# A graph layer's gathers: released by landings at first, and with more of them free

**Profiler page.** One profiled execution on the slowest core, in us unless ns is written; L12 is line 12 of the kernel. 1 busy time (PEld: TensorE's weight loads), 2 busy tenths in 40 slices (PEclk: granted clock), 3 DMA queues, 4 the chain that ended last, 5 costly groups with the idle time before them and its releaser, 6 DMA issues.

```text
span 1441.8 us, 28115 instructions
## 1 busy us (share of the span) xinstructions
PE 1316.2 (91%) x9736; PEld 1064.3 (74%) x9736; DVE 1145.6 (79%) x2905; ACT 629.1 (44%) x1307; POOL 787.6 (55%) x820
## 2 busy tenths in 40 slices
PE   1117879999999999999999999999999999999998
PEld 1014758888888888878878878878878888788787
DVE  8896658888888888888887987887887887888740
ACT  6704143552553453453453354354354355255243
POOL 0067776656656655555555655655565555565400
PEclk9557989999999999999999999999999999999999
DMA  9331323133233233223323313313313313313300
GB/s 296 152 104 52 109 56 112 52 101 110 54 98 112 56 95 108 74 76 106 91 61 104 109 48 99 110 47 101 108 49 98 108 49 99 108 48 99 99 8 12
DMA packets 75737, 128.98 MB, mean 89 GB/s; under 512 B 18702, under 2 KB 57184, under 8 KB 70992
## 3 DMA queue, kind: packets, MB, share of 16 engines
q1 hardware_dynamic: 49470, 72.56, 15.3%
q0 software_dynamic: 25856, 53.00, 13.3%
q10 hardware_dynamic: 274, 1.60, 0.4%
HBM read 114.00 MB, written 13.10 MB: 88 GB/s over the span
## 4 chain that ended last, share of the span: by engine, by line
PE 78%; DVE 7%; DMA 5%; issue 5%; ACT 3%; POOL 2%; SPq 0%; DVEq 0%; POOLq 0%
PE banks L803 22%; PE banks L748 17%; PE banks L765 14%; PE banks L669 7%; PE banks L817 5%; PE banks L786 5%; DMA arena<-unit_codes 3%; PE banks L719 2%; POOL ring L598 2%; PE banks L775 2%; ACT arena L1000 2%; PE banks L778 1%; DMA xin<-in_x_dram 1%; DVE arena L1405 1%; DVE arena L1450 1%
## 5 line engine op out<-in xcount | busy, mean ns | idle before, releaser
L598 POOL DMA_INDIRECT ring<-h_table,idx_all x808 | 785.8, 973 | 570.9 <-issue 199.9
L803 PE MATMUL banks<-dense,w 128*128 128x256 f32 (+1 forms) x1568 | 416.7, 384 | 6.0 <-DMA ring<-h_table,idx_all 5.7
L1085 ACT CAST arena<-banks 128x512 f16<-128x512 f32 x600 | 328.2, 580 | 149.1 <-PE banks L748 143.9
L748 PE MATMUL banks<-xin,arena 128*128 128x256 f16 (+1 forms) x2352 | 327.9, 275 | 23.3 <-DVE arena L1450 18.7
L803 PEld LDWEIGHTS banks<-dense,w 128*128 128x128 f32 x1568 | 264.1, 191 | 41.9 <-ACT dense L1057 9.9
L748 PEld LDWEIGHTS banks<-xin,arena 128*128 128x128 f16 (+1 forms) x2352 | 220.2, 98 | 87.8 <-issue 28.3
L765 PE MATMUL banks<-arena 128*128 128x257 f16 x2352 | 268.0, 273 | 0.0
L765 PEld LDWEIGHTS banks<-arena 128*128 128x128 f16 x2352 | 226.8, 97 | 37.8 <-issue 3.5
L1461 DVE TENSOR_SCALAR arena<-node,qd 128x256 f16<-128x256 f16 x1176 | 239.6, 295 | 1.4 <-PE banks L765 1.3
L1450 DVE TENSOR_SCALAR arena<-arena,code_ptr 128x768 f16<-128x768 f16 (+1 forms) x384 | 155.4, 457 | 63.1 <-DMA arena<-unit_codes 37.8
L669 PE MATMUL banks<-ring,onehot 128*128 (+1 forms) x950 | 177.3, 277 | 4.7 <-issue 4.5
(11 more groups left out here) (126 smaller groups left out, 954.3 us busy)
## 6 DMA issues: line engine op xcount, KB each, us to landing
arena<-unit_codes SPq DMA_DIRECT2D x24, 1568.0 KB, 7.4
ring<-h_table,idx_all POOLq DMA_INDIRECT x808, 2.5
xin<-in_x_dram SPq DMA_DIRECT2D x6, 1024.0 KB, 18.5
h_table<-xin SPq DMA_DIRECT2D x6, 1024.0 KB, 4.1
tblk<-h_table SPq DMA_DIRECT2D x48, 128.0 KB
xblk<-in_x_dram SPq DMA_DIRECT2D x48, 128.0 KB
out_dram<-dense SPq DMA_DIRECT2D x48, 128.0 KB
w<-in_L_gnn_W_dram SPq DMA_DIRECT2D x1, 1024.0 KB, 7.8
```

Of the source, the lines that this page charges most:

```text
L598: nc.gpsimd.indirect_dma_start(out=ring_tiles[:, t % RING, 0:2 * D], out_offset=None, in_=table, in_offset=bass.IndirectOffsetOnAxis(ap=id ...
L748: mm = nc.tensor.matmul(to, wide_l[0:rows, piece % WSLOTS, k, j, :], tab[0:rows, 2 * g + j, :], start=(j == 0), stop=(j == 1))
L803: mm = nc.tensor.matmul(l3_ps[c][:, 0:w], w2[:, q, c * P:(c + 1) * P], h2T[:, q, 0:w], start=(q == 0), stop=(q == HC - 1))
L1085: nc.scalar.copy(unit_msgs[:, 2 * pr:2 * pr + wide_of, 0:2 * D], unit_ps[pr % 2][:, 0:wide_of * 2 * D].rearrange("p (g d) -> p g d", d=2 * ...
```

**Old kernel.**

| | before |
|---|---|
| time, median of 3 (lowest to highest) | 1441.22 us (1439.86 to 1441.87) |
| profiled execution: time, span | 1443.63 us, 1441.8 us |
| TensorE matmul busy | 1316.2 us, 91% |
| VectorE busy | 1145.6 us, 79% |
| GpSimd busy (nearly all gathers) | 787.6 us, 55% |
| ScalarE busy | 629.1 us, 44% |
| gathers (L598) | 808, 973 ns mean, 2.5 us median from issue to landing |

**Computes.**

```python
h = jnp.maximum(_layernorm(x, axis=-1), 0.0)
msgs = h[src]
agg = jax.ops.segment_sum(msgs, dst, num_segments=12500)
deg = jax.ops.segment_sum(jnp.ones((200000,)), dst, num_segments=12500)
agg = agg / jnp.maximum(deg, 1.0)[:, None]
g = jax.nn.relu(agg @ Wg + h @ Ws + bg)
g = jnp.tanh(g @ W1 + b1)          # 128 -> 512
g = jnp.tanh(g @ W2 + b2)          # 512 -> 512
out = x + (g @ W3 + b3)            # 512 -> 128
```

**Change tried.** One hold of the gathers after the sixth pair (for `qlT_ready`, the codes of unit 0) is taken out. The first 24 pairs instead of 14 need no hand-over. Every pair from the second to the 52nd waits until the last gather of the pair before it has landed. The extra hand-over in each of periods 1 to 6 is taken out, and in the opening the hand-overs are fewer and attached to other matmuls.

```diff
-FIRST_DUOS = 6
-OPEN_DUOS = 14
+OPEN_DUOS = 24
+PACED_DUOS = 52
...
-CATCH_UP = 6
...
+            def wait_for_landing(t):
+
+                wait_alone(pool, gathered[t // GT % RG], 16 * (t // RING * GT + t % GT + 1), issuing)
+
             for d in range(DUOS):
-                if d == FIRST_DUOS:
-                    pool.wait_ge(qlT_ready, 1)
-                elif d >= OPEN_DUOS:
+                if 0 < d < PACED_DUOS:
+                    wait_for_landing(DUO * d - 1)
+                if d >= OPEN_DUOS:
                     wait_alone(pool, duo_free, d - OPEN_DUOS + 1, issuing)
                 gather_duo(d)
...
-                    gather_pairs(n, range(pr, pr + PAIRS_BETWEEN[slot]), gives=(18,) if 1 <= n <= CATCH_UP else ())
+                    gather_pairs(n, range(pr, pr + PAIRS_BETWEEN[slot]))
...
-            gather_pairs(0, range(PAIRS // 2 + 1), gives=range(1, 13, 2))
+            gather_pairs(0, range(PAIRS // 2 + 1), gives=(1, 5, 9))
             carry_groups(1)
-            gather_pairs(0, range(PAIRS // 2 + 1, 21), gives=(14, 16, 18, 20))
+            gather_pairs(0, range(PAIRS // 2 + 1, 21), gives=(16, 20))
             segment(0, (3, 12))
...
-            layer4(0, gives=(0,))
+            layer4(0)
             turn_out(0, 2)
-            sum_unit(0, range(NP - 2), gives=(0, 2, 4))
-            segment(2, (3, 9, 15))
+            sum_unit(0, range(NP - 2))
+            segment(2, (1, 3, 5, 7, 9, 11))
             sum_unit(0, range(NP - 2, NP), gives=(NP - 2, NP - 1))
-            segment(3, (3, 9, 15))
+            segment(3, (3, 7, 11, 15))
```

**Predicted.** The prediction took the gathers to bound the opening and TensorE the end. Pairs of 4.25 us instead of 2.5 start step 5 75 us later, at 293 us: 1441.2 + 75 = 1516 us, range 1500 to 1531.

**After the run.** The kernel now needs 7.3% more time.

| | before | after |
|---|---|---|
| time, median of 8 (lowest to highest) | 1441.82 us (1439.86 to 1443.24) | 1547.87 us (1544.56 to 1550.23) |
| ratio to before, 95% interval | | 1.0735 (1.0723 to 1.0746) |
| profiled execution: time, span | 1443.63 us, 1441.8 us | 1544.19 us, 1542.3 us |
| TensorE matmul busy | 1316.2 us | 1325.5 us |

A forecast was written before the change was run, and what follows sets the result against it.

The forecast's parts named there:

- the opening's delay reaches the end in full: TensorE, 99% busy in program order from about 200 us, gives no earlier wait back; step 5's 75 us delay adds fully.
- all 52 pairs up to step 5 count: In the opening, step 5's last landing near 71.6 + 52 x 4.25 - 0.5 = 292 us; it begins at 293 us.
- The length of a pair: Paced gathers on GpSimd: 1.25 us to second issue, 2.48 to landing, 0.4 to 0.6 to restart; about 4.25 us, not 2.5.
- off the path: The gathers' hold ending at 94.93 us: its removal takes out 8 us that the prediction placed off the path.
- the 24 free pairs only replace the missing hand-overs: Opening gathers: the added free hand-overs only replace the missing ones; no time was added to the sum for them.
- The other side: Opening pairs last 2.8 us, step 5 begins on time, the hold's removal saves waits: near 1436 us; chance of faster 0.03.

**Why the direction was right and the size too small.**

**The main cause.** Waiting for each pair's landing takes the overlap out of the gathers. A gather lands about 2.47 us behind its issue, but the next leaves after 1.25 us; unpaced, about two are under way at a time, and the supply goes by the issue, 2.5 us a pair. Paced, each pair pays the second gather's landing and the time until GpSimd goes on: 4.75 us a pair on average. Put into the kernel before by itself, the pacing gave 1547.8 us in one execution, the time of the full change (1547.9 us). With the pacing taken out of the full change, the kernel took 1435.4 us. The loss goes with the number of waits: against the 1435.4 us without any, 12 waits cost 23.8 us (2.0 each), 25 cost 53.5 us (2.1 each), 51 cost 112.4 us (2.2 each).

**That the opening's delay reaches the end in full: right.** The prediction said that TensorE, which works in program order and is 99% busy from about 200 us on, can't catch up. Step 5, the last sum whose gathers are all paced (it needs the first 104, which are 52 pairs), began 99.6 us later, and the span was 100.5 us longer.

**That all 52 pairs up to step 5 count: right.** The prediction took step 5's last landing as 52 times the length of a pair. Its last landing was the last paced one, at 316.7 us, and TensorE still waited 14.0 us for it. With only 26 pairs paced, step 5 began 44.6 us late instead of 99.6 us.

**The length of a pair: the step that failed.** The prediction put 4.25 us, as 1.25 us to the second issue, 2.48 us to its landing and an estimate of 0.4 to 0.6 us until GpSimd begins the next. The first term was right, the second right for an undisturbed landing; for the third no row was given, and it was too small. Over 51 intervals 4.75 - 4.25 = 0.5 us make 25.6 us; the first pair left 1 us earlier than before, so step 5 began at 317.6 us instead of the forecast 293. These 24.6 us are most of the 32 us by which 1516 us was short; 5.5 us more lie between the profiled executions and the medians. Two parts of the 25.6 us:

- From a landing to the next gather it took 0.80 us, and 0.89 us in the stretch where a pair has two waits (for the landing and for a hand-over), not 0.4 to 0.6 us. An undisturbed pair thus lasts 4.52 us (the median of the first 23 intervals) or 4.63 us (of the later ones). Four of the later intervals ended with a hand-over instead of a landing; they lasted 4.58 to 4.67 us, like their neighbours, so beyond the 0.09 us of the second wait the hand-overs show no part in the loss.
- Every landing was taken as 2.48 us. Three were much longer: the first, 3.60 us, and one beside each of the two code transfers, 6.12 and 5.36 us. Together they are 3.60 + 6.12 + 5.36 - 3 x 2.47 = 7.7 us more. While gathers overlap, a late landing delays only who needs it; when each pair waits for the last, it delays every later one.

The 7.7 us leave 25.6 - 7.7 = 17.9 us, or 0.35 us in each of the 51 intervals, nearly all of it the first part (4.52 and 4.63 us are 0.27 and 0.38 us over 4.25). That the longer landings come from the code transfers is read from the overlap in time; no run was made without those transfers. The pacing doesn't make them: in the kernel before, the gathers issued from 94 to 104 us, beside its first code transfer, landed after 4.7 us in the median and 6.2 us at most, and the prediction could have read that there.

The 0.8 us could have been read before, too. GpSimd's wait for a landing has the form of its wait for a hand-over (`wait_alone`: a wait and an increment of a spare semaphore, in an instruction of its own ahead of the gather). In the kernel before, the gathers that such a wait held back began 0.8 us behind the hand-over in the median, as the one at 239.29 us did. The chain of waits after shows it at a hand-over of TensorE, with the 0.75 us of issue that a landing has (POOLq L71 is the instruction of the wait):

```profile
297.78 0.45 PE banks L806 x2
298.23 0.01 POOLq L71
298.24 0.75 issue
298.99 0.94 POOL ring L597
```

The first gather is held by a wait without such an instruction, and begins 0.28 us behind the landing that it waits for:

```profile
64.00 6.33 DMA h_table<-xin
70.33 0.28 issue
70.61 1.11 POOL ring L597
```

Whether the form of the wait makes the 0.5 us between the two is not shown: no run paced the pairs with the other form.

**The hold and the hand-overs: the removal was worth something, unseen behind the pacing.** The prediction called the hold's 8 us "off the path". In the kernel before that is not so: TensorE waits for gathers ahead of steps 1, 3 and 4 (idle time in brackets):

```profile
135.02 2.96 PE L669 MATMUL banks<-ring,onehot 128*128 x19 [1.36 <-issue]
...
175.31 4.45 PE L669 MATMUL banks<-ring,onehot 128*128 x19 [3.19 <-issue]
...
195.32 1.22 PE L803 MATMUL banks<-dense,w 128*128 128x256 f32 x2 [5.75 <-DMA ring<-h_table,idx_all]
```

With the hold gone and nothing paced, step 5 began 6.7 us earlier and the time fell from 1441.1 to 1435.4 us. In the change as made, the prediction's sum wasn't hurt by it, since the paced gathers are later anyhow: with the hold kept and the pacing put in, the time was that of the full change. That the 24 free pairs only replace the missing hand-overs was right: without the pacing they cost nothing that can be seen.

**The other side.** The prediction's way to a faster kernel asked for a pair of 2.8 us. The shortest of the 51 intervals was 4.44 us. Its sum didn't hold either: by its own working 52 pairs of 2.8 us bring step 5 to 218 us, where it stood, so about 1441 us and not 1436. The 1435.4 us of the unpaced kernel came with pairs of 2.5 us.

The Trainium skill, "DMA: Bandwidth & Descriptors", section "Anatomy of one DMA — SWDGE (gpsimd) path", states a fixed cost of about 2.0 us for a DMA, most of it the confirmation of its last write. The trace agrees in kind: most gathers land 2.4 to 2.5 us behind their issue whether others are under way (a median of 2.5 us before) or nearly none (2.5 us after), so waiting for it leaves GpSimd idle where it could issue. What part of the 2.4 to 2.5 us is the confirmation, no run here shows.

**What to carry to other kernels.**

Before a wait for a DMA's completion is put into a stream of DMAs, compare the length of its issue with its time to landing: if the second is longer, the wait makes the stream as slow as landing plus restart, and one wait for every eight gathers cost 23.8 us where one for every two cost 112.4 us. Multiply the excess by the number of waits ahead of the consumer from which on nothing catches up. Read the restart from a wait of the same form on the same engine, instead of guessing it: here a hand-over's wait had it, 0.8 us, while the first gather, whose wait is of another form, would have given 0.28 us. Read also how long landings take beside large transfers, since a paced stream passes each late one on. A hold at the head of a stream that binds can be worth most of its length, even if no wait in the chain names it: here 5.6 us for an idle time of 7.5 us.

**What the runs showed of the hardware.**

- From a gather's landing to GpSimd's next gather 0.8 us went by where GpSimd had been waiting for that landing in an instruction of its own, and 0.8 us behind a hand-over of TensorE; between two gathers without a wait to be met it was 0.30 us.
- The time to landing did not fall when the gathers were thinned out: 2.48 us in the median of the 51 landings that were waited for, 2.46 and 2.49 us in the unpaced stream of before.
- Beside a 1.5 MB transfer that kept the core's DMA engines mostly nine tenths busy, one gather's landing took 6.12 us; beside the next such transfer another's took 5.36 us.
- TensorE ran slower around the waits. Between 218 and 318 us the granted clock was 0.65 after, with TensorE busy for 35.5 of the 100 us, and 1.00 before, with 99.1 us busy. Over steps 0 to 5 the median of the 114 matmuls on the ring took 422 ns after and 273 ns before. Up to step 5 this cost next to nothing, since step 5 waited 14.0 us for its gathers all the same. The first two matmuls behind that wait took 1.22 us, where the same two took 0.59 us in the kernel before without a wait ahead of them: the lower and the upper of the two levels, 1.2 and 2.4 GHz.
